# Attention and a routed MLP: places for the tokens from fixed spaces, rows gathered by token number, and the first five expert tiles moved up

## What was changed

- Each expert gets a fixed space of 16 tiles' worth of places. A token's place is its expert's base plus its rank (`choose`, `read_ranks`, `add_ranks`), and GpSimd scatters only the token's number, one word, to `tokens_by_place`, pair by pair.
- The rows (normalised row and residual, 256 words) are stored by token with plain DMAs from a ring of four buffers, and each tile is fetched in two steps: SyncE loads its 128 numbers, GpSimd gathers its 128 rows with an indirect DMA. The scatter of the output stays.
- Which expert and which space a tile has comes from tables that VectorE works out from the counts (`make_table`), once after six pairs for tiles 0 to 4, which hold only full tiles, and once after all eight.
- Tiles 0 to 4 start right behind the last slot, with the routing of the last batches worked in between; tiles 5 to 22 follow.
- The router's weights, with their mean taken out, are multiplied into Wo and the biases once, in the front. Wo's product has 136 columns, the last eight of them the logits but for the scale; the transpose and the product per batch go. The residual's share of the logits comes from the front's staged rows (`through_router`).
- The empty rows, the copy of the rows by ScalarE and the 28 unread matmuls go; 14 unread matmuls are put ahead of the first weights' arrival.

```diff
-TOKEN_COL, EXPERT_COL = 2 * D, 2 * D + 1
-WIDTH = 2 * D + 2
-NO_TOKEN = 2 * TOKENS
+EARLY_TILES = 5
+EARLY_PAIR = 5
+SPACE = E * B
+NO_TOKEN = TOKENS
+RING = 4
...
-    tiles_dram = nc.dram_tensor("tile_rows", (TILES * S, WIDTH), f32).ap()
+    rows_dram = nc.dram_tensor("rows_by_token", (TOKENS + 1, 2 * D), f32).ap()
+    list_dram = nc.dram_tensor("tokens_by_place", ((SPACE + TILES) * S, 1), u32).ap()
...
-        def hand_out(eng, e, p):
...
-        def find_jumps(eng, e, p):
...
-        def find_places(eng, e, p):
...
-            def empty_tiles(n):
...
+            sp.wait_ge(empty_ok, 1)
+            sp.dma_start(list_dram.rearrange("(p j) o -> p (j o)", p=128), no_tokens[:, :]).then_inc(lists_empty, 16)
+            for n in (B - 2, B - 1):
+                sp.dma_start(rows_dram[n * S:(n + 1) * S, :], no_row[:, :]).then_inc(lists_empty, 16)
+            sp.dma_start(rows_dram[TOKENS:TOKENS + 1, :], no_row[0:1, :]).then_inc(lists_empty, 16)
             for pair in range(EARLY):
                 stack(pair)
-                if pair < 3:
-                    empty_tiles(pair)
...
+            def store_rows(n):
+                if n == B - 2:
+                    sp.wait_ge(lists_empty, 64)
+                sp.wait_ge(x2n_ok, n + 1)
+                sp.dma_start(rows_dram[n * S:(n + 1) * S, :], x2[n % RING][:, 0:2 * D]).then_inc(rows_out[n // 2], 16)
...
-            def load_tile(j, q):
...
+            def load_numbers(j):
+                if j >= 8:
+                    sp.wait_ge(scattered[j % 4], 16 * ((j - 8) // 4 + 1))
+                space = sp.value_load(spaces[:, j:j + 1].bitcast(i32), min_val=0, max_val=SPACE + TILES - 1)
+                sp.dma_start(numbers[j % 8][:, :], list_dram[bass.ds(space * S, S), :]).then_inc(numbered[j % 8], 16)
+            def all_written(p_from, p_to):
+                for p in range(p_from, p_to):
+                    sp.wait_ge(placed[p], 32)
+                    sp.wait_ge(rows_out[p], 32)
+            sp.wait_ge(tables_ok, 1)
+            all_written(0, EARLY_PAIR + 1)
+            for j in range(EARLY_TILES):
+                load_numbers(j)
+            for n in (B - 2, B - 1):
+                store_rows(n)
+            sp.wait_ge(tables_ok, 2)
+            all_written(EARLY_PAIR + 1, PAIRS)
+            for j in range(EARLY_TILES, TILES):
+                load_numbers(j)
...
-            def scatter_rows(q, c):
...
+            pool.wait_ge(xr_ok, PAIRS)
+            def rstd_of_x2(n):
+                u = n % 2
+                pool.wait_ge(x2_var, n + 1)
+                g.tensor_tensor(var2[u][:, :], mv2[u][:, 1:2], eps[:, :], ALU.add).then_inc(eps_added, 1)
+                pool.wait_ge(eps_added, n + 1)
+                g.tensor_tensor(rstd2[u][:, :], var2[u][:, :], power[:, 0:1], ALU.pow).then_inc(x2_rstd, 1)
+            def count_pair(p):
+                pool.wait_ge(rank_mm, p + 1)
+                g.tensor_tensor(seen[:, 0, :], seen[:, 1, :], onehot[:, 1, :], ALU.add).then_inc(seen_ok, 1)
+            def note_places(p):
+                pool.wait_ge(place_ok, p + 1)
+                if p == 0:
+                    pool.wait_ge(lists_empty, 64)
                 for k in range(2):
-                    g.indirect_dma_start(tiles_dram[:, :], bass.IndirectOffsetOnAxis(place_at[:, k:k + 1], 0),
-                                         rows[:, 2 * c + k, :], None).then_inc(placed[k], 16)
-            def slot_fn(b, p, u, c, now, nxt, prev, prev2, route):
+                    g.indirect_dma_start(list_dram, bass.IndirectOffsetOnAxis(place_at[p % 2][:, k:k + 1], 0),
+                                         tokens[:, 2 * p + k:2 * p + k + 1].bitcast(u32), None).then_inc(placed[p], 16)
+            def slot_fn(b, p, u, now, nxt, prev, prev2, route):
                 if now:
-                    xb = xb_all[:, bass.ds(b, 1), :].rearrange("t o d -> t (o d)")
...
+                    g.tensor_tensor(x_all[:, b, :], x_all[:, b, :], obias[:, :], ALU.add).then_inc(xb_ready, 1)
+                if route:
+                    count_pair(p - 2)
+                if prev:
+                    rstd_of_x2(b - 1)
+                if route:
+                    note_places(p - 2)
...
+            def gather(j):
+                q = j % 4
+                pool.wait_ge(numbered[j % 8], 16 * (j // 8 + 1))
+                wait(pool, gotT_mm, j - 3)
+                wait(pool, base_ok, j - 3)
+                g.indirect_dma_start(got[q][:, :], None, rows_dram,
+                                     bass.IndirectOffsetOnAxis(numbers[j % 8][:, :], 0)).then_inc(loaded[q], 16)
+            def add_b2(j):
+                q = j % 4
+                pool.wait_ge(loaded[q], 16 * (j // 4 + 1))
+                e = pool.value_load(experts[:, j:j + 1].bitcast(i32), min_val=0, max_val=E - 1)
+                wait(pool, final_ok, j - 3)
+                g.tensor_tensor(base[q][:, :], got[q][:, D:2 * D], b2_sb[:, bass.ds(e * D, D)],
+                                ALU.add).then_inc(base_ok, 1)
+            def scatter(j):
+                if j < 0:
+                    return
+                pool.wait_ge(final_ok, j + 1)
+                g.indirect_dma_start(out, bass.IndirectOffsetOnAxis(numbers[j % 8][:, :], 0),
+                                     final[j % 4][:, :], None, bounds_check=TOKENS - 1,
+                                     oob_is_err=False).then_inc(scattered[j % 4], 16)
+            gather(0)
+            gather(1)
+            count_pair(PAIRS - 2)
+            note_places(PAIRS - 2)
+            gather(2)
+            rstd_of_x2(B - 1)
             pool.wait_ge(in_ffn, 16 * N_IN_FFN)
-            def note_expert(j, i, q):
...
+            for j in range(TILES + 2):
+                if j < TILES:
+                    add_b2(j)
+                scatter(j - 2)
+                if j == 1:
+                    count_pair(PAIRS - 1)
+                    note_places(PAIRS - 1)
+                if j + 3 < EARLY_TILES or EARLY_TILES + 3 <= j + 3 < TILES:
+                    gather(j + 3)
+                if j == EARLY_TILES - 1:
+                    for k in range(3):
+                        gather(EARLY_TILES + k)
...
-                    act.wait_ge(x2n_ok, b - 1)
-                    if before(b, 6):
-                        act.wait_ge(placed[u], 16 * (p - 2))
-                    a.copy(rows[:, 2 * (1 - c) + u, 0:2 * D], x2[u][:, :]).then_inc(row_ok, 1)
...
+            def through_router(pair):
+                dve.wait_ge(v_ok, pair + 1)
+                v.tensor_tensor(x_all[:, 2 * pair:2 * pair + 2, D:D + E],
+                                bank[6 + pair % 2][:, 2 * D:2 * D + 2 * E].rearrange("t (k e) -> t k e", k=2),
+                                std1[:, 2 * pair:2 * pair + 2].unsqueeze(2).to_broadcast([128, 2, E]),
+                                ALU.mult).then_inc(xr_ok, 1)
...
+            def add_up(n):
+                row = x2[n % RING]
+                if n >= RING:
+                    dve.wait_ge(rows_out[(n - RING) // 2], 32)
+                dve.wait_ge(wo_mm, n + 1)
+                dve.wait_ge(xb_ready, n + 1)
+                v.tensor_tensor(row[:, D:], bank[6][:, 0:D + E], x_all[:, n, :], ALU.add).then_inc(wo_read, 1)
+                dve.drain()
+                v.bn_stats(stats2[:, :], row[:, D:2 * D])
+                dve.drain()
+                wait(dve, eps_added, n - 1)
+                v.bn_aggr(mv2[n % 2][:, :], stats2[:, :]).then_inc(x2_var, 1)
+            def normalise(n):
+                row, u = x2[n % RING], n % 2
+                dve.wait_ge(x2_rstd, n + 1)
+                v.scalar_tensor_tensor(logits[:, u, :], row[:, 2 * D:], rstd2[u][:, 0:1], rb_sb[:, :], ALU.mult, ALU.add)
+                v.tensor_scalar(row[:, 0:D], row[:, D:2 * D], mv2[u][:, 0:1], rstd2[u][:, 0:1],
+                                ALU.subtract, ALU.mult).then_inc(x2n_ok, 1)
...
+            def choose(p):
+                dve.drain()
+                for k in range(2):
+                    v.max(top[:, k, :], logits[:, k, :])
+                dve.drain()
+                for k in range(2):
+                    v.max_index(topi[:, k, :], top[:, k, :], logits[:, k, :])
+                dve.drain()
+                wait(dve, seen_ok, p)
+                v.tensor_tensor(onehot[:, :, :], number[:, :].unsqueeze(1).to_broadcast([128, 2, E]),
+                                topi[:, :, 0:1].to_broadcast([128, 2, E]), ALU.is_equal)
+                dve.drain()
+                v.tensor_tensor(seen[:, 1, :], seen[:, 0, :], onehot[:, 0, :], ALU.add).then_inc(onehot_ok, 1)
+            def read_ranks(p):
+                dve.wait_ge(rank_mm, p + 1)
+                v.tensor_tensor(chosen[:, :, :], bank[7][:, 0:2 * E].rearrange("t (k e) -> t k e", k=2),
+                                onehot[:, :, :], ALU.mult).then_inc(rank_read, 1)
+            def add_ranks(p):
+                if p >= 2:
+                    dve.wait_ge(placed[p - 2], 32)
+                dve.drain()
```

(225 more changed lines are left out.)

467 lines of the change are left out of this document (162 added, 305 removed).

## What the kernel has to compute

```python
def xattn(q, k, v, Wq, bq, Wk, bk, Wv, bv, Wo, bo):        # 16 heads of 8
    scores = einsum('bhqd,bhkd->bhqk', heads(q @ Wq.T + bq), heads(k @ Wk.T + bk)) / sqrt(8)
    out = einsum('bhqk,bhkd->bhqd', softmax(scores), heads(v @ Wv.T + bv))
    return merge(out) @ Wo.T + bo

def ffn(x, router_w, router_b, w1, b1, w2, b2):            # 8 experts, one per token
    top1 = argmax(softmax(x @ router_w + router_b), axis=-1)
    for i in range(8):
        a, g = split(x @ w1[i] + b1[i], 2)
        y = (a * sigmoid(g)) @ w2[i] + b2[i]
        out = out + where(top1 == i, y, 0)
    return out

x = x + xattn(layernorm(x), ctx, ctx, ...)
x = x + ffn(layernorm(x), ...)
```

## Baseline

| | us |
|---|---|
| median of 3 runs (lowest, highest) | 267.68 (264.63, 270.97) |
| the profiled execution | 268.48, span 266.8, granted TensorE clock 0.834 |
| 30 to 45 us: TensorE busy 2.89 of 15; DMA share 0.90, 197 GB/s; the longest wait of TensorE | 8.4, for a DMA into `qk_all` |
| 60 to 150 us (the slots): TensorE busy 67.2 of 90, VectorE 57.4, ScalarE 45.0, GpSimd 47.1 | granted clock 0.66 to 0.89 by stretches of 15 |
| 162 to 174 us (behind the slots): TensorE busy 4.6 of 12 | granted clock 0.70, then 0.50 |
| 200 to 258 us (the tiles): TensorE busy 57.63 of 58, GpSimd 33.02 | granted clock 1.00 |
| last matmul of the chain to the end of the span | 10.2 |

### One profiled run, no edit

One profiled execution on the slowest core, in us unless ns is written; L12 is line 12 of the kernel. 1 busy time (PEld: TensorE's weight loads), 2 busy tenths in 40 slices (PEclk: granted clock), 3 DMA queues, 4 the chain that ended last, 5 costly groups with the idle time before them and its releaser, 6 DMA issues.

```text
span 266.8 us, 6848 instructions
## 1 busy us (share of the span) xinstructions
PE 191.1 (72%) x1981; PEld 149.0 (56%) x1981; DVE 146.4 (55%) x543; ACT 131.3 (49%) x322; POOL 139.2 (52%) x392
## 2 busy tenths in 40 slices
PE   0797414768687648767768584419899999999980
PEld 0586202545454535545545352203699999999970
DVE  4778622566676465664566733360355565555650
ACT  7887302555555444553535533300656656666630
POOL 6579960011166467364674676652325655565532
PEclk9999855697979795795777957556999999999997
DMA  6806995254422154331343512013212212221000
GB/s 140 230 1 181 247 236 110 63 173 114 118 64 71 53 159 163 113 110 64 122 159 122 144 49 91 0 40 105 63 45 59 64 61 72 63 74 57 8 8 3
DMA packets 30853, 25.47 MB, mean 95 GB/s; under 512 B 3283, under 2 KB 28756, under 8 KB 30816
## 3 DMA queue, kind: packets, MB, share of 16 engines
q1 hardware_dynamic: 29024, 21.48, 29.8%
q0 software_dynamic: 1504, 3.17, 3.4%
q10 hardware_dynamic: 288, 0.37, 0.9%
HBM read 12.32 MB, written 6.66 MB: 71 GB/s over the span
## 4 chain that ended last, share of the span: by engine, by line
PE 38%; POOL 17%; issue 13%; SPq 10%; DVE 6%; POOLq 4%; ACT 4%; DMA 4%; DVEq 1%; ACTq 1%
PE bank L1003 7%; SPq L311 7%; PE scores L987 5%; PE bank L883 4%; POOL tile_rows L445 4%; PE bank L968 3%; PE scoresT L987 3%; PE scores L996 3%; PE scoresT L996 3%; DMA qk_all<-maxT 3%; POOL rstd L456 2%; DVE rowmax L680 2%; SPq L335 2%; PE scores L862 2%; POOL rstd L399 2%
## 5 line engine op out<-in xcount | busy, mean ns | idle before, releaser
L680 DVE TENSOR_REDUCE rowmax<-scores 128x8 f32<-128x1024 f32 x32 | 39.0, 1220 | 22.1 <-PE scores L862 22.0
L546 ACT ACTIVATE probsT<-scoresT 128x1024 f32<-128x1024 f32 x32 | 32.7, 1022 | 18.3 <-PE scoresT L872 17.9
L495 POOL DMA_INDIRECT out<-final,numbers x23 | 22.6, 984 | 30.7 <-DVE final L800 29.9
L552 ACT COPY maxT<-bank 24x128 bf16<-24x128 bf16 x32 | 8.2, 255 | 46.4 <-PE bank L911 46.4
L883 PE MATMUL bank<-probsT,vpad 128*32 128x128 f32 x512 | 26.4, 338 | 2.3 <-ACT probsT L546 2.2
L454 POOL TENSOR_TENSOR var<-mv,eps 128x1 f32<-128x1 f32 x16 | 3.1, 192 | 47.0 <-DVE mv L705 47.0
L1003 PE MATMUL bank<-w_sb,ctx_all 128*128 x184 | 25.5, 281 | 2.0 <-DVE final L800 1.5
L791 DVE SCALAR_TENSOR_TENSOR ctx_all<-scores,columns_sb,sig 128x128 f32<-128x128 f32 x48 | 13.6, 344 | 20.7 <-ACT sig L612 20.7
L872 PE MATMUL scoresT<-qk_all 64*128 64x128 bf16 x256 | 15.8, 257 | 12.7 <-DMA qk_all<-maxT 12.7
L1003 PEld LDWEIGHTS bank<-w_sb,ctx_all 128*128 128x128 f32 x184 | 22.3, 191 | 3.9 <-issue 2.9
L595 ACT COPY w_now<-w_sb 128x512 f32 x23 | 14.4, 626 | 14.1 <-POOL experts L475 13.9
(11 more groups left out here) (178 smaller groups left out, 502.3 us busy)
## 6 DMA issues: line engine op xcount, KB each, us to landing
qk_all<-w_sb SPq DMA_DIRECT2D x48, 128.0 KB, 2.8
w_sb<-w SPq DMA_DIRECT2D x8, 512.0 KB, 3.6
got<-tile_rows SPq DMA_DIRECT2D x23, 129.0 KB, 2.1
tile_rows<-empty SPq DMA_DIRECT2D x5, 516.0 KB, 4.8
w_sb<-w SPq DMA_DIRECT2D x8, 256.0 KB, 4.1
qk_all<-maxT SPq DMA_DIRECT2D x64, 3.0 KB
x_all<-x SPq DMA_DIRECT2D x1, 768.0 KB, 8.8
ctx_all<-ctx SPq DMA_DIRECT2D x1, 768.0 KB, 10.6
```

Of the source, the lines that this page charges most:

```text
L495: g.indirect_dma_start(out, bass.IndirectOffsetOnAxis(numbers[k][:, :], 0), final[k][:, :], None, bounds_check=TOKENS - 1, oob_is_err=Fals ...
L546: a.activation(probsT[g][:, :, :, :].rearrange("k h j q -> k (h j q)"), scoresT[:, :, :].rearrange("k h q -> k (h q)"), ACT.Exp, scale=flo ...
L680: v.tensor_reduce(rowmax[w][:, g, :, 0, :], scores[:, :, :].rearrange("t h (j k) -> t h j k", j=QUAD), X, ALU.max).then_inc(max_ok, 1)
```

## A guess before measuring

It took DMA waits to bound the front, TensorE, partly idle, the slots, and TensorE the tiles, with GpSimd binding some 15 tiles after the change; 267.7 - 4 - 10 - 17 + 12 = 248.7, said as 248 us, range 236 to 260.

## Measured

Run time went up by 8.7%.

The changed kernel takes 293.29 us, median of 4 runs (287.62 to 296.36), against 267.66 us before: 1.087 times the time before, 95% interval 1.061 to 1.112. The ratio is that of the means, 289.74 us against 266.65, without the runs that lay over 1.5% above the fastest of their kernel, two of the four here and one of the four before. The profiled execution took 287.62 us with a span of 285.9 us and a mean granted clock of 0.812.

What follows compares the result with a forecast made beforehand.

Steps and rivals of the forecast that it cites:

- what comes with the change: Costs added by the change: GpSimd issuing two indirect DMAs per tile, bounding some 15 tiles, +12 us.
- the chain to the second list: Behind the slots: choice, ranks, two scatters, a load of numbers and a gather, a long chain without its own price.
- The front, forecast 4 us shorter: Around 30 to 45 us: 0.33 MB replaces 1.5 MB of fills sharing queues with the stacking; 4 us saved.
- The slots, forecast 10 us shorter: In the slots: the transpose, its wait, GpSimd's placing and ScalarE's row copies leave, saving 10 us.
- the 16 us of idle time: TensorE's idle time inside the slots ahead of the normalised row's transpose, about 16 us, part expected to become other waits.
- Behind the slots, forecast 17 us gained: From the slots' end to tile 5: five tiles run early, tile 5 comes 23 us behind the slots, 17 us gained.
- GpSimd in the tiles, forecast 12 us longer: In the tiles: GpSimd needs 3.7 to 4.1 us against TensorE's 3.0, bounding some 15 tiles; +12 us.
- The 0.75 us of issue: In the tiles: GpSimd's issue time, 0.75 us, counted within its present 2.4 us per tile.
- the sum of 248: Whole kernel: 267.7 - 4 - 10 - 17 + 12 = 248.7 us, stated as 248.
- The danger that the prediction named: In the tiles: GpSimd's gaps lower TensorE's clock to 0.5, 18 tiles add 30 us, about 278 us; slower: 0.02.
- Its better case: Whole kernel: a gather that hides and slots that gain all 16 us would give 234 us.

## Afterwards

### Why the prediction was wrong

**The cause of the outcome** is the scatter of token numbers, 128 words packed into neighbouring places in HBM, twice per pair of batches. Its median time to land is 8.5 us in the changed kernel, and the DMAs issued behind it are held back with it. With the same 16 scatters, but the places 64 bytes apart, the kernel takes 249.7 us instead of 293.3; without them it takes 246.8. So their packing costs some 40 us (43.6 by these medians, 40.2 by the means that the ratios use, 37.7 by the spans of the profiled executions), and without that cost the change makes the kernel 18 to 20 us faster: 0.930 times the time before instead of 1.087.

**Step that failed: what comes with the change.** The prediction counted two scatters of a word as part of the chain to the second list and gave them no price of their own, and the others had no term at all, nor had what waits behind them; the only new cost in its sum was GpSimd's issue in the tiles, 12 us. The row scatter before moved 1032 bytes per token and landed in 3.8 us; this one moves 4 and lands in 8.5. Where the time went can be read by stretch, against the kernel with the places 64 bytes apart. In the slots it is 21.2 us (119.7 against 98.5): the maxima's DMAs took up to 10.6 us behind a pair of scatters, and TensorE waited 25.3 us for them instead of 4.8. It also waited 9.3 us less for VectorE's reductions, and was busy for 82.9 us instead of 73.1 with the same products, at a mean granted clock of 0.74 against 0.86. The lower clock goes away with the packing too, but no run separates its share. Between the slots and tile 5 it is 17.3 us (54.5 against 37.2): the list, the load of b2 (the experts' second bias; 10.2 us against 4.0) and two gathers landed late. Together 38.5 us; the other two stretches differ by 0.2 and 0.6 us the other way.

The Trainium skill, page "DMA: Bandwidth & Descriptors", section "Queues, rings and completion order", says that a DMA's semaphore increment lands only after every earlier write of that DMA engine, across its queues. The trace agrees: in a kernel of nothing but such scatters and small copies, a copy inside SBUF came back after 6.6 to 8.5 us behind a pair of packed scatters, and after 1.9 behind spaced ones. Whether its data or only its signal was late, no run here shows. The same page, section "Specifications", says that below 512 bytes a DMA engine reads, modifies and writes. By itself that isn't the cost here: in the same kind of kernel words of 4 bytes, 16 bytes or more apart, landed in 2.1 to 2.2 us, elements of 512 bytes in 2.2 and of 1024 in 2.4. Whether such reads and writes of neighbouring words wait for each other, no run shows.

**The front, forecast 4 us shorter: wrong.** The fills of empty rows did go (six DMAs, 3.0 MB in all, where the description of the kernel before speaks of five), and so did a wait of 8.4 us for a DMA. But the slots now wait 7.7 us for GpSimd, which works out the constants of the tables behind all else that it does in the front. The first product of the second scores moved from 43.1 to 44.5 us, and to 44.7 with the places 64 bytes apart. No run moved these constants forward.

**The slots, forecast 10 us shorter: right in kind, too small.** Freed of the wait for the normalised row and of GpSimd's placing, they took 6.3 us each until the first scatter, and 98.5 us in all with the places 64 bytes apart, 20.5 less than before. The doubt that part of the 16 us of idle time would turn into other waits was too careful; the gain is even above the 16, at a granted clock of 0.86 in place of 0.78. The measured kernel lost all of it again to the scatters.

**Behind the slots, forecast 17 us gained: too much even without the cause.** With the places 64 bytes apart tile 5 comes 37.2 us behind the slots' end, where 23 to 24.5 were forecast and 41.5 were before: a gain of 4.3 us. TensorE waits 4.7 us for b2 and 2.2 us for the first gather, then for the last pair's choice and ranks and for tile 5's gather (2.0, 1.5 and 1.1 us), and many of the products run at the lower granted clock (2.07 us for a group that takes 1.13 later on).

**GpSimd in the tiles, forecast 12 us longer: wrong.** The stretch from tile 5 to the end is 4.8 us longer with the places 64 bytes apart (67.9 against 63.1), 4.2 in the changed kernel; 2.8 of either lie behind GpSimd's last scatter (6.8 us to the end of the span against 4.0), for which no run gives a cause. GpSimd is full, as forecast, but at 3.0 us per tile, TensorE's own pace, and not at 3.7 to 4.1 (the prediction's terms add up to 3.8 to 4.3): 1.02 for the scatter, 0.97 for the gather, about 0.5 for the addition, 0.30 and 0.17 between them. The 0.75 us of issue, read where GpSimd had waited for its input, was charged to each tile, and shrank to 0.17 where the engine ran without a pause; two small copies that the change removes were charged too.

So the sum of 248 stands near the 249.7 of the kernel with spaced places only by luck, because these terms cancel: the front 6 us too good, the slots 10 too poor, the stretch behind them 13 too good, the tiles 7 too poor. The danger that the prediction named, a clock that falls in the tiles because of GpSimd's gaps (278 us), didn't come: it was granted in full from 225 to 270 us. Its better case is a wrong sum: with the gather hidden and 16 us gained in the slots its terms give 231 us, not 234.

### What to carry to other kernels

A scatter is not priced by its bytes: look for how near its elements lie to each other, and put words that are scattered one by one at least 16 bytes apart (only 64 were tried in the whole kernel), even at the cost of a larger list and strided reads. When a kernel's small DMAs grow slow together, look for a slow one issued just ahead of them, on another queue too, before blaming the traffic. Take an issue cost from a place where the engine runs without a pause; behind a wait it includes time that a busy engine hides.

### What the runs showed of the hardware

- With nothing else moving, 128 words scattered from SBUF to HBM land in 7.3 to 8.2 us when packed at 4 bytes, 3.4 at 8 bytes, 2.1 to 2.2 at 16 bytes and more. Elements of 8 bytes side by side take 3.4, of 32 bytes 2.1. It makes little difference whether neighbouring words come from neighbouring tokens (7.3) or from every eighth (7.9). These are medians of six in one execution. Which part of the chip makes them wait for each other stays open.
- In the whole kernel DMAs of SyncE's queue that don't touch HBM at all took up to 10.8 us behind packed scatters (10.6 for a load of maxima).
- GpSimd can issue a gather, an addition of 128x128 and a scatter every 3.0 us.
